# Relations' gather pass: a slot's stages over three turns, and registers loaded for two turns at once

## The chip, the cores and the metric

One core of a Trainium2 chip runs the whole program: TensorE (PE), VectorE (DVE), ScalarE (ACT), GpSimd (POOL) and SyncE (SP), each with its own queue, tied by semaphores. The metric is the device time of one execution in microseconds.

## The reference

Four graph layers run one after the other on 6250 nodes with 256 features. The change touches the last part of the last one: messages of 100,000 edges, already computed per source node and relation (`rel_table`), are summed by destination node, and every node's sum goes through gates and three small layers:

```python
    agg = jax.ops.segment_sum(msgs, dst, num_segments=n_nodes)
    gates = agg @ W_ih.T + b_ih + b_hh
    i, f, g, o = jnp.split(gates, 4, axis=-1)
    c = jax.nn.sigmoid(i) * jnp.tanh(g)
    hn = jax.nn.sigmoid(o) * jnp.tanh(c)
    x = jax.nn.relu(hn @ W1.T + b1)
    x = jax.nn.relu(x @ W2.T + b2)
    return x @ W3.T + b3
```

## The kernel before

The nodes are 49 tiles of 128, the edges (sorted by destination) 782 chunks of 128. A chunk that spans several tiles is taken once for each, so there are 830 steps. A step gathers 128 rows of `rel_table` by an indirect DMA from GpSimd (`gathers`, L864), multiplies them on TensorE by a 128x128 one-hot matrix that says which edge goes to which node of the tile (L1307, two matmuls of 256 columns), and VectorE adds the product to the tile's row of `acc` (`add_sums`, L2046). Ten steps are a turn, with units 0 to 9; there are 83 turns, each with two halves of five steps.

Gathered rows lie in four homes of five rows: two halves of `ring`, part of `tbuf`, part of `rb`. Even turns use `ring`, odd turns the other two. TensorE waits for each row in `ring`, and for all five rows in the other homes. ScalarE copies a half's five index columns to `idx_slot` (`put_indices`, L1466) once the matmuls of four halves before have left the home; GpSimd waits for that. The products go to five PSUM banks in turn, so that TensorE may be five steps ahead of VectorE's adds. VectorE makes the one-hots of a half in one instruction, half a turn ahead (`make_onehots`, L2037).

The tile numbers of the adds are data. VectorE loads them from `step_row` to registers at the start of each turn, ten at once (`step_tiles`, L2049), and two numbers of the turn's slot from `turn_row` (L2267). Such a load is in VectorE's queue, so what stands behind it waits.

Beside the steps each turn puts one finished tile, a slot, through the gates and layers. The stages of slot n, with the engine and the semaphore that the next one waits for:

- VectorE `fi_take_sums` (L1684): copy of the tile's sums to `fi_sums`, once all earlier adds are done
- TensorE `slot_T` (L943): transpose; ScalarE `slot_take_T` (L1599): copy to `hT`
- TensorE `gates_P` (L1277): four columns for i and g, two for o, four matmuls of 128 columns each; ScalarE `gates` (L1610): sigmoid and tanh, to `xb`
- VectorE `fi_cells` (L2246), ScalarE `fi_tanh` (L1603), VectorE `fi_states` (L2251)
- TensorE `layer_P` 1, 2, 3 (L1289); ScalarE `layer` 1, 2 (L1618)
- VectorE `fi_result` (L2256, L2259): adds bias and residual; SyncE loads the residual and stores the row

Each of these has one buffer. An engine's stages stand at fixed units of its turn: stages of slot i in turn i (`front`), the later ones in turn i + 1 (`back`). TensorE has the transpose at unit 1, gates from unit 3 to 8, the layers at 4, 6 and 8 of the next turn; VectorE has the copy and the cell at unit 0, the state at 2, the result at 9. VectorE's loop holds one turn, TensorE's and ScalarE's hold two. After the turns, three last slots (and a skipped loop) are put through one by one (`more_slots`).

Of the kernel before, what the change touches and what calls it, by code (L numbers as in the profile page):

```python
# [11 lines left out]
ACT = mybir.ActivationFunctionType  # L12
AX = mybir.AxisListType.X

P = 128
# [4 lines left out]
def build(nc, io, out):  # L20
# [3 lines left out]
    N, D = io["x"].shape  # L24
# [6 lines left out]
    U = 10  # L31
    HALF = U // 2
    TURNS = STEPS // U
    assert TURNS * U == STEPS
    SB = -(-(STEPS + HALF) // P)
    B = 7
# [6 lines left out]
    H2 = D // 2  # L43
    Q = D // P
# [40 lines left out]
    with ctx:  # L85
# [417 lines left out]

        def layer_count(n, unit):
            return n * len(LAYERS) + (LAYERS.index(unit) + 1)

        def more_slots(eng, reg, slot, skip, regs=None, first=0):
            eng.load([reg], left_row[0:1, 4 * T - 1:4 * T])
# [426 lines left out]
        def _(pe):  # L935
# [354 lines left out]
                    last.then_inc(sem("layer_P"), 1)  # L1290
                return f

            def edge_pass(front, back):
                pe.wait_ge(*ev("fi_params", 16 * NLOADS["fi"]))

                def turn(i, lag, r0):
                    for u in range(U):
                        if u in front:
                            front[u](i)
                        if lag > 0 and u in back:  # L1300
                            back[u](i - 1)
                        r, v = r0 + u // HALF, u % HALF
                        if r < 2 or v == 0:
                            pe.wait_ge(*ev(home(FI, r, v), landed(i * 2 + u // HALF, r)))
                        pe.wait_ge(*ev("onehot", i * U + (ONEHOTS[FI] + u + 1)))
                        pe.wait_ge(*ev("summed", i * U + (STEPS + u + 1)))
                        nc.tensor.matmul(psum[:, u % GB, 0:D], onehot[:, u, :], homes[r][:, v, 0:D],  # L1307
                                         start=True, stop=True).then_inc(sem("mm"), 1)


                for i in range(2):
                    turn(i, i, 2 * i)
                with pe.Fori(1, TURNS // 2) as i:
                    turn(i * 2, 1, 0)
                    turn(i * 2 + 1, 1, 2)
                for i in range(TURNS // 2 * 2, TURNS):
                    turn(i, 1, i % 2 * 2)
                for u in sorted(back):
                    back[u](TURNS - 1)

                def skip():
                    pe.wait_ge(*ev("layer_taken", 1 + layer_count(TURNS - 1, LAYERS[-1])))
                    pe.wait_ge(*ev("slot_taken", 1 + 2 * TURNS))
                    for n, name in enumerate(["slot_T"] + ["slot_P"] * 2 + ["layer_P"] * len(LAYERS)):
                        nc.tensor.matmul(psum[:, 7, 511 - n:512 - n], ident[:], ident[:, 0:1], start=True,
                                         stop=True).then_inc(sem(name), BY_TURNS)

                def all_of(n, *tiles):
                    for stage in (front, back):
                        for u in sorted(stage):  # L1330
                            stage[u](n)

                more_slots(pe, regs[0], all_of, skip)

            edge_pass({1: slot_T} | {3 + b: gates_P(BANK_P, (0, 2), b, "ig") for b in range(2 * Q)}
                      | {3 + 2 * Q + b: gates_P(BANK_T, (3,), b, "o") for b in range(Q)},
                      {4: layer_P("1", [(wbuf[:, q, W1_AT:W1_AT + H2], fi_state[:, q * P:(q + 1) * P]) for q in range(Q)], P),
                       6: layer_P("2", [(w2, fi_1)], P), 8: layer_P("3", [(fi_2, w3)], D)})


        @block.scalar
        def _(act):
# [278 lines left out]
            def edge_pass(idx, slot, counts):  # L1621
# [18 lines left out]
                for behind, f in slot[0] + slot[1]:  # L1640
                    if behind:
                        f(TURNS - behind)

                def skip():
                    act.wait_ge(*ev("layer_taken", 1 + layer_count(TURNS - 1, LAYERS[-1])))
                    for name, times in counts:
                        at = next(columns)
                        nc.scalar.copy(act_carrier[:, at:at + 1], part[:]).then_inc(sem(name), BY_TURNS * times)

                def all_of(n, *tiles):  # L1650
                    for now in range(2):
                        for behind, f in slot[0] + slot[1]:
                            if behind == now:
                                f(n)
# [10 lines left out]
        def _(dve):  # L1665
            V = nc.vector
            regs = [dve.alloc_register(f"dve_tile{u}") for u in range(4 * HALF)]
            slot_regs = [dve.alloc_register(f"dve_slot{n}") for n in range(2)]

            def then(ins, name, value=1):  # L1670
                ins.then_inc(sem(name), 1)
# [589 lines left out]
            def edge_pass(front, back, counts):  # L2261
                make_onehots(0, 0)
                dve.wait_ge(*ev("acc_zero", 2))

                def turn(i, last):
                    tiles = step_tiles(i * 2, 2)
                    V.load(slot_regs, turn_row[0:1, bass.ds(i * TW + READ, 2)])  # L2267
                    for u in range(U):
                        if u in front:
                            summed_at[0] = i * U + (GB + STEPS * FI + u)  # L2270
                            front[u](i, V.snap(slot_regs[0], min_val=0, max_val=SPARE), None)
                        if last and u in back:
                            back[u](i - 1, None, None)
                        if u % HALF == 0:
                            make_onehots(i * U + (u + HALF), (u + HALF) % U)
                        add_sums(i * U + u, FI, u % GB, (tiles[0] + tiles[1])[u], D)
# [6 lines left out]
                for u in sorted(back):  # L2283
                    back[u](TURNS - 1, None, None)

                def skip():
                    for name, times in counts:
                        at = next(columns)
                        V.memset(carrier[:, at:at + 1], 0.0).then_inc(sem(name), BY_TURNS * times)

                def all_of(n, *tiles):
                    for stage in (front, back):
                        for u in sorted(stage):
                            stage[u](n, *tiles)
# [30 lines left out]
```

## Time and profile before

| | us |
|---|---|
| median of 3 runs | 8223.66 (8214.58 to 8223.80) |
| profiled execution | 8218.44 |
| its span | 8216.6 |
| first gather of the relations' pass starts | 6891.28 |
| VectorE's last add of the pass starts | 8168.18 |

The span covers everything from the first to the last instruction; the profiled execution's own time is 1.8 us longer. Over the whole span TensorE is busy for 80%, VectorE 45%, ScalarE 30% and GpSimd 29%, but that is a mean over stages with different limits. The relations' pass is the last 16% of the span. Times in the rows below are microseconds from the span's start. A row of a timeline that covers several instructions ("x4") has them merged; matmuls overlap a little, so the distance from start to start is their cost.

### The profile page before, as it was taken

The page shows a single profiled execution, that of the slowest core. Times are in us where ns is not written, and L with a number is a line of the kernel's source. Part 1 is how long each engine was busy: PE and PEld are TensorE (multiplying, and loading weights), DVE is VectorE, ACT ScalarE, POOL GpSimd, SP SyncE. Part 2 cuts the span into 40 slices and gives each one's busy share as a digit, 9 for nine tenths or more (in the row PEclk, how much of TensorE's full clock was granted, in tenths as well). Part 3 has the DMA queues.
Part 4 walks back from the last instruction along what each step waited for, and adds up shares of the span by engine and source line. Part 5 has one row for each costly group of instructions (what it writes and reads, how often), then busy time and mean ns, then how long its engine had stood idle before and what let it go on. Part 6 is the DMA issues. An engine that isn't in the chain of part 4 may idle for free.

```text
span 8216.6 us, 125004 instructions
## 1 busy us (share of the span) xinstructions
PE 6600.7 (80%) x29456; PEld 4876.3 (59%) x29457; DVE 3723.3 (45%) x11036; ACT 2461.9 (30%) x6790; POOL 2395.1 (29%) x3589
## 2 busy tenths in 40 slices
PE   1777777789999999998788886499989995677676
PEld 0222222268878777776555554378877884666665
DVE  4888888801111111222677777412223333444443
ACT  0877777700000001111222221212223333222222
POOL 1111111100010001111777772000011114666664
PEclk9988889889999999998788887699999997888888
DMA  3555455487787787774333332588887772333332
GB/s 87 182 182 182 181 182 183 179 301 277 276 327 276 272 312 269 258 249 165 100 105 105 106 105 75 190 310 294 317 300 242 242 243 81 103 103 102 103 102 76
DMA packets 661160, 1591.48 MB, mean 194 GB/s; under 512 B 84103, under 2 KB 299160, under 8 KB 660825
## 3 DMA queue, kind: packets, MB, share of 16 engines
q1 hardware_dynamic: 534441, 1221.78, 41.9%
q0 software_dynamic: 126512, 366.84, 15.2%
q8 instruction: 142, 2.33, 0.1%
q14 instruction: 65, 0.53, 0.0%
HBM read 1199.09 MB, written 395.63 MB: 194 GB/s over the span
## 4 chain that ended last, share of the span: by engine, by line
PE 34%; issue 5%; DVEq 4%; DVE 3%; DMA 3%; POOL 3%; ACT 1%; SPq 0%; POOLq 0%; ACTq 0%
PE psum L1071 13%; PE psum L1307 5%; PE psum L1211 5%; PE psum L1277 3%; DVEq L2049 2%; PE psum L1199 2%; PE psum L1289 1%; POOL ring L864 1%; PE psum L1031 1%; PE psum L1187 1%; PE psum L943 1%; PE psum L1040 1%; DMA slab<-adj 1%; DMA g_own<-own_dram 1%; DMA rb<-res 1%
## 5 line engine op out<-in xcount | busy, mean ns | idle before, releaser
L1071 PE MATMUL psum<-X,slab 128*128 128x512 f32 x12495 | 3114.4, 403 | 177.9 <-DMA slab<-adj 138.5
L1071 PEld LDWEIGHTS psum<-X,slab 128*128 128x128 f32 x12495 | 2350.8, 191 | 716.2 <-DMA slab<-adj 119.7
L2046 DVE TENSOR_TENSOR acc<-acc,psum 128x264 f32 (+1 forms) x1660 | 700.3, 422 | 662.4 <-PE psum L1307 398.0
L1151 PE MATMUL psum<-hot_j,hot_key 128*128 128x392 bf16 x2348 | 670.8, 371 | 319.4 <-ACT hot_key L1410 201.0
L1925 DVE SCALAR_TENSOR_TENSOR staged<-staged,keep_all,psum 128x392 fp32r<-128x392 f32 x1174 | 727.6, 620 | 172.0 <-PE psum L1151 171.7
L1392 ACT ACTIVATE key_sq<-iota_row,edge_key 128x128 f32<-128x128 f32 x2348 | 744.9, 390 | 2.3 <-DVE staged L1861 2.3
L794 POOL DMA_DIRECT2D table<-s_tab x147 | 80.2, 546 | 2051.5 <-DVE s_tab L1893 2051.5
L1910 DVE TENSOR_SCALAR hot_j<-iota_j,edge_col 128x392 bf16<-128x392 bf16 x2348 | 643.0, 318 | 0.0
L1893 DVE TENSOR_TENSOR s_tab<-psum,s_tab 128x256 fp32r<-128x256 f32 x196 | 83.1, 424 | 1198.9 <-ACT s_tab L1353 1198.9
L763 POOL TENSOR_TENSOR ends_fold<-fold,ends_all 128x16 fp32r<-128x16 f32 x1174 | 271.0, 231 | 1186.7 <-PE psum L1161 1163.3
L1161 PE MATMUL psum<-staged,ends_fold 128*16 128x392 f32 x1174 | 559.7, 477 | 24.5 <-DVE staged L1925 1.2
L1348 ACT COPY s_hT<-psum 128x256 f32<-128x256 f32 x392 | 144.8, 369 | 1441.1 <-PE psum L943 1441.1
L1151 PEld LDWEIGHTS psum<-hot_j,hot_key 128*128 128x128 bf16 x2348 | 155.3, 105 | 676.8 <-ACT hot_key L1410 353.2
L948 PE MATMUL psum<-wbuf,s_hT 128*128 128x256 f32 (+1 forms) x2156 | 539.8, 389 | 6.5 <-ACT s_hT L1348 6.5
L864 POOL DMA_INDIRECT ring<-rel_table,idx_slot x420 | 423.7, 1009 | 231.5 <-ACT idx_slot L1466 127.7
L948 PEld LDWEIGHTS psum<-wbuf,s_hT 128*128 128x128 f32 x2156 | 427.6, 203 | 80.8 <-ACT s_hT L1348 12.1
L864 POOL DMA_INDIRECT ring<-gat_table,idx_slot x420 | 402.3, 958 | 127.8 <-issue 126.6
L943 PE MATMUL psum<-ident,hbuf 128*128 128x128 f32 x270 | 84.2, 418 | 440.6 <-DVE hbuf L1684 376.8
L1410 ACT ACTIVATE hot_key<-key_sq,ones 128x512 bf16<-128x512 f32 x587 | 416.3, 709 | 0.0
L1277 PEld LDWEIGHTS psum<-hT,wbuf 128*128 128x128 f32 x2064 | 377.2, 230 | 46.8 <-ACT hT L1599 2.6
L1277 PE MATMUL psum<-hT,wbuf 128*128 128x128 f32 x2064 | 374.1, 314 | 1.4 <-ACT hT L1599 1.4
L1948 DVE TENSOR_REDUCE g_x<-psum 128x256 f32<-128x512 f32 x245 | 149.7, 683 | 478.7 <-PE psum L1071 473.8
(351 smaller groups left out, 8346.2 us busy)
## 6 DMA issues: line engine op xcount, KB each, us to landing
slab<-adj SPq DMA_DIRECT2D x385, 1344.0 KB, 6.2
slab<-adj SPq DMA_DIRECT2D x315, 896.0 KB, 5.7
adj<-staged SPq DMA_DIRECT2D x1174, 196.0 KB, 1.9
X<-table SPq DMA_DIRECT2D x35, 1792.0 KB, 14.7
table<-s_tab POOLq DMA_DIRECT2D x147, 256.0 KB, 2.9
g_own<-own_dram POOLq DMA_DIRECT2D x35, 896.0 KB, 8.4
own_dram<-s_out POOLq DMA_DIRECT2D x147, 128.0 KB, 5.1
table<-s_tab SPq DMA_DIRECT2D x49, 256.0 KB, 2.1
```

The costliest lines, as they stand in the source:

```text
L864: nc.gpsimd.indirect_dma_start(out=to, out_offset=None, in_=tab, in_offset=bass.IndirectOffsetOnAxis(ap=idx_slot[:, r * HALF + u:r * HALF ...
L948: last = nc.tensor.matmul(ps[:, 0:n], s_hT[:, q, :], w(q), start=(q == 0), stop=(q == Q - 1))
L1071: last = nc.tensor.matmul(sums_of(j), slab[:, c % SLABS, u, j * P:(j + 1) * P], X[:, d, :], start=(d == 0), stop=(d == KT - 1))
L1151: last = nc.tensor.matmul(psum[:, s % 4, 0:J], hot_key[:, s // 2 % 4, s % 2, h, :], hot_j[:, s % 4, h, :], start=(h == 0), stop=(h == 1))
L1161: nc.tensor.matmul(psum[0:FOLD, BANK_DEG, 0:J], ends_fold[:, s % 4, :], staged[:, s % AT_ONCE, :], start=static and t * BUILD + s == 0, st ...
L1211: nc.tensor.matmul(psum[:, v, 0:GW], onehot[:, r * HALF + v, :], homes[r][:, v, :], start=True, stop=True).then_inc(sem("mm"), 1)
L1277: last = nc.tensor.matmul(psum[:, bank, b * P:(b + 1) * P], wbuf[:, q, at:at + P], hT[:, q, :], start=(q == 0), stop=(q == Q - 1))
L1392: last = nc.scalar.activation(key_sq[:, m % 3, s % 2, h, :], iota_row[:], ACT.Square, bias=edge_key[:, h, bass.ds(t * BUILD + s, 1)], scal ...
L1410: nc.scalar.activation(hot_key[:, m % 4, :, :, :], key_sq[:, m % 3, :, :, :], ACT.Relu, bias=ones[:, 0:1], scale=-2.0).then_inc(sem("hot_k ...
L1910: V.tensor_scalar(hot_j[:, s % 4, h, :], iota_j[:], edge_col[:, h, bass.ds(n, 1)], None, op0=ALU.is_equal).then_inc(sem("hot_j"), 1)
L1925: V.scalar_tensor_tensor(out=staged[:, s % AT_ONCE, :], in0=staged[:, (s - 1) % AT_ONCE, :].bitcast(F32), scalar=keep_all[:, bass.ds(n, 1) ...
L2046: V.tensor_tensor(a, a, psum[:, bank, 0:w], ALU.add).then_inc(sem("summed"), 1)
```

## The change

A slot's stages stand in one list per engine with a place `at`; the place's tens are the turns by which the stage is behind, its ones the unit. Before, the places ran to the end of the second turn; now they run into the third. VectorE's loop holds two turns and loads 20 tile numbers and a run of five slot numbers (of which it uses the first and the last) for both. ScalarE has its stages at units too, with the indices put at units 4 and 9.

```diff
+        def at_unit(stages, i, u):
+
+            for at, stage in stages:
+                behind, unit = divmod(at, U)
+                n = i - behind if behind else i
+                if unit == u and not (isinstance(n, int) and not 0 <= n < TURNS):
+                    yield n, stage
+
+        def after_turns(stages, *args):
+
+            for i in range(TURNS, TURNS + 3):
+                for u in range(U):
+                    for n, stage in at_unit([s for s in stages if s[0] // U], i, u):
+                        stage(n, *args)
...
-            edge_pass({1: slot_T} | {3 + b: gates_P(BANK_P, (0, 2), b, "ig") for b in range(2 * Q)}
-                      | {3 + 2 * Q + b: gates_P(BANK_T, (3,), b, "o") for b in range(Q)},
-                      {4: layer_P("1", [(wbuf[:, q, W1_AT:W1_AT + H2], fi_state[:, q * P:(q + 1) * P]) for q in range(Q)], P),
-                       6: layer_P("2", [(w2, fi_1)], P), 8: layer_P("3", [(fi_2, w3)], D)})
+            edge_pass([(4, slot_T)] + [(6 + b, gates_P(BANK_P, (0, 2), b, "ig")) for b in range(2 * Q)]
+                      + [(U + b, gates_P(BANK_T, (3,), b, "o")) for b in range(Q)]
+                      + [(U + 5, layer_P("1", [(wbuf[:, q, W1_AT:W1_AT + H2], fi_state[:, q * P:(q + 1) * P]) for q in range(Q)], P)),
+                         (U + 8, layer_P("2", [(w2, fi_1)], P)), (2 * U + 2, layer_P("3", [(fi_2, w3)], D))])
...
-                    for h in range(2):
-                        for behind, f in slot[h]:
-                            if not isinstance(i, int) or i >= behind:
-                                f(i - behind)
-                        if not isinstance(i, int) or 2 * i + 4 + h < HALVES:
+                    for u in range(U):
+                        for n, stage in at_unit(stages, i, u):
+                            stage(n)
+                        h = u // HALF
+                        if u % HALF == HALF - 1 and (not isinstance(i, int) or 2 * i + 4 + h < HALVES):
                             put_indices(i * 2 + (4 + h), at + h, FI, idx)
...
-            edge_pass(idx_rel, ([(1, fi_tanh), (0, slot_take_T)],
-                                [(1, layer("1", fi_1, b_1)), (0, gates("ig", BANK_P, ((0, ACT.Sigmoid, fi_i), (2, ACT.Tanh, fi_g)))),
-                                 (1, layer("2", fi_2, b_2)), (0, gates("o", BANK_T, ((3, ACT.Sigmoid, fi_o),)))]),
+            edge_pass(idx_rel, [(HALF, slot_take_T), (U, gates("ig", BANK_P, ((0, ACT.Sigmoid, fi_i), (2, ACT.Tanh, fi_g)))),
+                                (U + 1, gates("o", BANK_T, ((3, ACT.Sigmoid, fi_o),))), (U + 2, fi_tanh),
+                                (U + HALF + 1, layer("1", fi_1, b_1)), (U + HALF + 3, layer("2", fi_2, b_2))],
...
+                def turns(i, count):
+
+                    tiles = step_tiles(i * 2, 2 * count)
+                    V.load(slot_regs[0:(count - 1) * TW + 1], turn_row[0:1, bass.ds(i * TW + READ, (count - 1) * TW + 1)])
+                    for m in range(count):
+                        turn(i + m, tiles[2 * m] + tiles[2 * m + 1], slot_regs[m * TW])
...
-                turn(0, False)
-                with dve.Fori(1, TURNS) as i:
-                    turn(i, True)
+                turns(0, 1)
+                turns(1, 2)
+                with dve.Fori(1, TURNS // 2) as i:
+                    turns(i * 2 + 1, 2)
...
-            edge_pass({0: fi_take_sums}, {0: fi_cells, 2: fi_states, 9: fi_result},
+            edge_pass([(0, fi_take_sums), (U + 1, fi_cells), (U + 4, fi_states), (2 * U + 4, fi_result)],
```

TensorE in turn 1, the first with rows in `tbuf`, before (L943 is the transpose of the sums, L1277 a gate column, L1289 a layer, L1307 a ring step):

```order
L1307 MATMUL psum<-tbuf,onehot 128x256
L943 MATMUL psum<-ident,hbuf 128x128 x2
L1307 MATMUL psum<-tbuf,onehot 128x256 x2
L1277 MATMUL psum<-hT,wbuf 128x128 x2
L1307 MATMUL psum<-tbuf,onehot 128x256
L1277 MATMUL psum<-hT,wbuf 128x128 x2
L1289 MATMUL psum<-hbuf,wbuf 128x128 x2
```

And after (the same lines are now L959, L1293, L1305 and L1321):

```order
L1293 MATMUL psum<-hT,wbuf 128x128 x2
L1321 MATMUL psum<-tbuf,onehot 128x256
L1293 MATMUL psum<-hT,wbuf 128x128 x2
L1321 MATMUL psum<-tbuf,onehot 128x256 x3
L959 MATMUL psum<-ident,hbuf 128x128 x2
L1321 MATMUL psum<-tbuf,onehot 128x256
L1305 MATMUL psum<-hbuf,wbuf 128x128 x2
```

The transpose stands behind four ring steps and two gate columns of the slot before, instead of behind one step; layer 1 stands one step behind it.

VectorE from the head of its loop, before (L1684 is the copy of the sums, L2246 the cell, L2037 the one-hots, L2046 an add):

```order
L2049 TENSOR_LOAD step_row
L2267 ISA
L2267 TENSOR_LOAD turn_row
L2271 ISA
L1684 ISA [waits summed]
L1684 TENSOR_SCALAR hbuf<-acc 128x256
L2245 ISA
L2246 TENSOR_TENSOR xb<-xb 128x256 [waits slot_taken]
L2037 ISA
L2037 TENSOR_TENSOR onehot<-iota_row,node_loc 128x640
L2043 REGISTER_ALU
L2045 ISA [waits summed,mm]
```

And the same head after, in a loop of two turns (L1692 is the copy, L2045 the one-hots, L2053 and L2054 the add):

```order
L2057 TENSOR_LOAD step_row
L2276 ISA
L2276 TENSOR_LOAD turn_row
L2284 ISA
L1692 ISA [waits summed]
L1692 TENSOR_SCALAR hbuf<-acc 128x256
L2045 ISA
L2045 TENSOR_TENSOR onehot<-iota_row,node_loc 128x640
L2051 REGISTER_ALU
L2053 ISA [waits summed,mm]
```

The loads stay ahead of the copy, once per two turns; the cell goes behind the first add. Four adds, the state and the result follow one another behind it:

```order
L2258 REGISTER_ALU [waits fi_tanh]
L2259 TENSOR_TENSOR hbuf<-xb 128x256 [waits slot_taken]
L2262 ISA
L2264 TENSOR_TENSOR xb<-psum,pbuf 128x256 [waits slot_out,layer_P]
L2265 REGISTER_ALU
L2267 TENSOR_TENSOR tbuf<-xb,rb 128x256 [waits slot_res,layer_taken]
```

This stands at unit 4 of VectorE after the change (L2259 is the state, L2264 and L2267 the result); before, the state was at unit 2 and the result at unit 9.

## Rows read from the trace of the kernel before

**Rows 1.** Busy us and instruction counts by stretch in the relations' gather pass
```profile
7000.00:7200.00 200.00, 139.65 (x705) 122.83 (x703) 93.70 (x224) 45.52 (x157) 131.31 (x132) 0.84 0.36 103
...
7400.00:7600.00 200.00, 139.08 (x702) 122.63 (x702) 93.42 (x223) 45.34 (x156) 131.98 (x131) 0.84 0.36 103
```

**Rows 2.** Waits of the steady stretch, 7000 to 8100 us: total, times, longest
```profile
DVE hbuf L1684 <- issue: 241.7, 72, 3.4
```

**Rows 3.** Chain of waits over two turns: start, length, what (q: an engine's sequencer)
```profile
7384.70 2.51 DVEq L2049
...
7398.52 0.45 PE psum L1307 x2
...
7399.10 0.09 DVE acc L2046
...
7400.59 2.52 DVEq L2049
...
7403.24 0.51 DVEq L2267
...
7415.41 2.54 DVEq L2049
```

**Rows 4.** VectorE around the start of a turn: start, length, instruction, idle before it
```profile
7400.23 0.41 DVE L2046 TENSOR_TENSOR acc<-acc,psum 128x256 f32 x1
7404.01 0.29 DVE L1684 TENSOR_SCALAR hbuf<-acc 128x256 f32 x1 [3.36 <-issue]
7404.22 0.42 DVE L2246 TENSOR_TENSOR xb<-xb 128x256 f32<-128x256 f32 x1
7404.55 0.82 DVE L2037 TENSOR_TENSOR onehot<-iota_row,node_loc 128x640 f32<-128x640 f32 x1
7405.29 0.41 DVE L2046 TENSOR_TENSOR acc<-acc,psum 128x256 f32 x1
```

**Rows 5.** TensorE in the same turn
```profile
7404.43 0.68 PE L943 MATMUL psum<-ident,hbuf 128*128 128x128 f32 x2 [4.62 <-DVE hbuf L1684]
...
7409.43 0.61 PE L1277 MATMUL psum<-hT,wbuf 128*128 128x128 f32 x4
7409.88 0.60 PE L1307 MATMUL psum<-rb,onehot 128*128 128x256 f32 x2
7410.31 0.61 PE L1277 MATMUL psum<-hT,wbuf 128*128 128x128 f32 x4
```

**Rows 6.** Stretches between two idle ones; the ninth figure is the granted clock
```profile
7388.50:7394.30 5.80, 5.77 (x21) 5.21 (x22) 2.90 (x7) 0.79 (x2) 3.38 (x4) 0.51 0.42 124
7394.30:7399.40 5.10, 5.10 (x34) 4.74 (x33) 2.63 (x6) 2.51 (x9) 2.94 (x3) 1.00 0.16 47
7404.40:7408.20 3.80, 3.77 (x13) 3.28 (x14) 2.48 (x6) 0.79 (x2) 2.89 (x4) 0.55 0.40 121
7408.20:7414.20 6.00, 6.00 (x42) 5.64 (x41) 3.03 (x7) 2.50 (x9) 3.41 (x4) 1.00 0.26 79
```

**Rows 7.** Waits of the attention layer's gather stage, 4000 to 4900 us
```profile
DVE acc L2046 <- issue: 166.2, 36, 4.6
```

**Rows 8.** VectorE at the end of the pass
```profile
8168.18 0.41 DVE L2046 TENSOR_TENSOR acc<-acc,psum 128x256 f32 x1
...
8168.63 0.43 DVE L2246 TENSOR_TENSOR xb<-xb 128x256 f32<-128x256 f32 x1
```

**Rows 9.** TensorE at the end of the pass
```profile
8170.02 0.71 PE L1289 MATMUL psum<-hbuf,wbuf 128*128 128x128 f32 x4 [2.69 <-DVE hbuf L2251]
...
8172.14 0.93 PE L1289 MATMUL psum<-hT,hbuf 128*128 128x256 f32 x2 [0.46 <-ACT hbuf L1618]
```

**Rows 10.** A stretch of the attention layer's gather stage
```profile
4200.00:4400.00 200.00, 160.92 (x775) 114.93 (x775) 147.37 (x434) 43.17 (x155) 152.49 (x157) 0.84 0.39 106
```

**Rows 11.** GpSimd in the turn of rows 4
```profile
7404.80 1.39 POOL L864 DMA_INDIRECT ring<-rel_table,idx_slot  x1 [0.30 <-issue]
7406.49 0.95 POOL L864 DMA_INDIRECT ring<-rel_table,idx_slot  x1 [0.30 <-issue]
```

More of the change, by code:

```diff
@@ L33, in build @@
     TURNS = STEPS // U
+    assert TURNS % 2 == 1
     assert TURNS * U == STEPS
@@ L1291, in layer_P, with edge_pass, turn @@
                 return f
-            def edge_pass(front, back):
+            def edge_pass(stages):
                 pe.wait_ge(*ev("fi_params", 16 * NLOADS["fi"]))
-                def turn(i, lag, r0):
+                def turn(i, r0):
                     for u in range(U):
[L1298 to L1301, printed above, removed]
+                        for n, stage in at_unit(stages, i, u):
+                            stage(n)
                         r, v = r0 + u // HALF, u % HALF
@@ L1311, in edge_pass @@
                 for i in range(2):
-                    turn(i, i, 2 * i)
+                    turn(i, 2 * i)
                 with pe.Fori(1, TURNS // 2) as i:
-                    turn(i * 2, 1, 0)
-                    turn(i * 2 + 1, 1, 2)
+                    turn(i * 2, 0)
+                    turn(i * 2 + 1, 2)
                 for i in range(TURNS // 2 * 2, TURNS):
-                    turn(i, 1, i % 2 * 2)
-                for u in sorted(back):
-                    back[u](TURNS - 1)
+                    turn(i, i % 2 * 2)
+                after_turns(stages)
                 def skip():
@@ L1619, in layer, with edge_pass @@
                 return f
-            def edge_pass(idx, slot, counts):
+            def edge_pass(idx, stages, counts):
                 for n in range(4):
@@ L1625, in turn @@
                 def turn(i, at):
-                    for h in range(2):
-                        for behind, f in slot[h]:
-                            if not isinstance(i, int) or i >= behind:
-                                f(i - behind)
-                        if not isinstance(i, int) or 2 * i + 4 + h < HALVES:
+                    for u in range(U):
+                        for n, stage in at_unit(stages, i, u):
+                            stage(n)
+                        h = u // HALF
+                        if u % HALF == HALF - 1 and (not isinstance(i, int) or 2 * i + 4 + h < HALVES):
                             put_indices(i * 2 + (4 + h), at + h, FI, idx)
@@ L1639, in edge_pass @@
                     turn(i, i % 2 * 2)
-                for behind, f in slot[0] + slot[1]:
-                    if behind:
-                        f(TURNS - behind)
+                after_turns(stages)
                 def skip():
@@ L1650, in all_of @@
                 def all_of(n, *tiles):
[L1651 to L1654, printed above, removed]
+                    for at, stage in stages:
+                        stage(n)
                 more_slots(act, left, all_of, skip)
-            edge_pass(idx_rel, ([(1, fi_tanh), (0, slot_take_T)],
-                                [(1, layer("1", fi_1, b_1)), (0, gates("ig", BANK_P, ((0, ACT.Sigmoid, fi_i), (2, ACT.Tanh, fi_g)))),
-                                 (1, layer("2", fi_2, b_2)), (0, gates("o", BANK_T, ((3, ACT.Sigmoid, fi_o),)))]),
+            edge_pass(idx_rel, [(HALF, slot_take_T), (U, gates("ig", BANK_P, ((0, ACT.Sigmoid, fi_i), (2, ACT.Tanh, fi_g)))),
+                                (U + 1, gates("o", BANK_T, ((3, ACT.Sigmoid, fi_o),))), (U + 2, fi_tanh),
+                                (U + HALF + 1, layer("1", fi_1, b_1)), (U + HALF + 3, layer("2", fi_2, b_2))],
                       (("fi_tanh", 1), ("slot_hT", 1), ("slot_taken", 2), ("layer_taken", 2)))
@@ L1667, in _ @@
             regs = [dve.alloc_register(f"dve_tile{u}") for u in range(4 * HALF)]
-            slot_regs = [dve.alloc_register(f"dve_slot{n}") for n in range(2)]
+            slot_regs = [dve.alloc_register(f"dve_slot{n}") for n in range(TW + 1)]
             def then(ins, name, value=1):
@@ L2259, in fi_result, with edge_pass, turn @@
                 V.tensor_tensor(tbuf[:, 0, 0:D], fi_3, rb[:, 0, :], ALU.add).then_inc(sem("fi_y"), 1)
-            def edge_pass(front, back, counts):
+            def edge_pass(stages, counts):
                 make_onehots(0, 0)
                 dve.wait_ge(*ev("acc_zero", 2))
-                def turn(i, last):
-                    tiles = step_tiles(i * 2, 2)
-                    V.load(slot_regs, turn_row[0:1, bass.ds(i * TW + READ, 2)])
+                def turns(i, count):
[3 more added lines that the diff above has]
+                        turn(i + m, tiles[2 * m] + tiles[2 * m + 1], slot_regs[m * TW])
+                def turn(i, tiles, read):
                     for u in range(U):
-                        if u in front:
+                        for n, stage in at_unit(stages, i, u):
                             summed_at[0] = i * U + (GB + STEPS * FI + u)
-                            front[u](i, V.snap(slot_regs[0], min_val=0, max_val=SPARE), None)
-                        if last and u in back:
-                            back[u](i - 1, None, None)
+                            stage(n, V.snap(read, min_val=0, max_val=SPARE), None)
                         if u % HALF == 0:
                             make_onehots(i * U + (u + HALF), (u + HALF) % U)
-                        add_sums(i * U + u, FI, u % GB, (tiles[0] + tiles[1])[u], D)
-                turn(0, False)
-                with dve.Fori(1, TURNS) as i:
-                    turn(i, True)
+                        add_sums(i * U + u, FI, u % GB, tiles[u], D)
+                turns(0, 1)
+                turns(1, 2)
+                with dve.Fori(1, TURNS // 2) as i:
+                    turns(i * 2 + 1, 2)
                 dve.wait_ge(*ev("summed", GB + STEPS * GATHERS))
                 summed_at[0] = GB + STEPS * GATHERS
-                for u in sorted(back):
-                    back[u](TURNS - 1, None, None)
+                after_turns(stages, None, None)
                 def skip():
@@ L2291, in all_of @@
                 def all_of(n, *tiles):
-                    for stage in (front, back):
-                        for u in sorted(stage):
-                            stage[u](n, *tiles)
+                    for at, stage in stages:
+                        stage(n, *tiles)
                 more_slots(V, regs[0], all_of, skip, regs[1:3])
-            edge_pass({0: fi_take_sums}, {0: fi_cells, 2: fi_states, 9: fi_result},
+            edge_pass([(0, fi_take_sums), (U + 1, fi_cells), (U + 4, fi_states), (2 * U + 4, fi_result)],
                       tuple((name, 1) for name in ("fi_sums", "fi_cell", "fi_state", "fi_y", "layer_taken")))
```

5 lines of the change are left out of this document (2 added, 3 removed).

## The prediction

> **What bounds the kernel now.** The change touches only the last stage, the relations' gather pass: 83 turns of ten steps. The busy shares by stretch [rows 1] come first: in every 200 us of it TensorE is busy for about 140 us, GpSimd for 131, VectorE for 93. Nobody is full, so the pass is bound by a chain of waits. The totals of waits [rows 2] name it: once a turn (72 times) VectorE is idle for up to 3.4 us without any releaser ("issue"), ahead of its copy of a slot's sums (hbuf L1684). GpSimd waits for indices too, but these follow the matmuls. The chain of waits [rows 3] says what VectorE does in those 3.4 us: after the turn's last add its queue loads registers, 2.52 us for the ten tile numbers (L2049) and 0.51 us for two slot numbers (L2267). From that add (7400.23) to the copy of the sums (7404.01) it is 3.78 us [rows 4], and 0.42 us later TensorE starts the transpose of the sums (L943), for which it sat idle 4.62 us [rows 5]. The loads start at 7384.70, 7400.59 and 7415.41: two turns take **30.71 us**.
>
> After each such wait TensorE runs at its lower level (1.2 GHz), for 5.8 us in one turn and 3.8 us in the next, then at 2.4 GHz (granted 0.51 and 0.55, then 1.00) [rows 6]. A turn's matmuls are thus worth 5.8/2 + 5.1 = 8.0 us at the upper level (the other turn 3.8/2 + 6.0 = 7.9). At that level, start to start [rows 5], a ring step is 0.43 us and one gate column 0.45.
>
> **The change part by part.**
>
> *Register loads for two turns at once.* A load costs 0.25 us per register (2.52/10, 0.51/2), with no fixed part to speak of. Before, two turns load 2 x (10 + 2) = 24 registers; after, 20 + 5 = 25 (the slot numbers lie four apart and are read as one run of five). Nothing is saved: 6.0 us become 6.3. But one turn of the pair has no stall, and the other has all of it. The gather stage of the attention layer, which loads 20 registers at once, shows what such a load looks like: 36 idle stretches of 4.6 us at VectorE [rows 7]. So in the loading turn, add to copy is 3.78 + 13 x 0.25 = 7.0 us. The Trainium skill's page DMA: Bandwidth & Descriptors (Latency and other measured facts) gives a register load from memory a floor of about 0.6 us, which unrolling amortizes. By that, two loads fewer per pair would save some 1.2 us, an estimate from that page. The row speaks against it: two registers took 0.51 us, less than the floor.
>
> *Stages spread over three turns.* TensorE's work stays the same in number; it gets something to do before the sums come: four ring steps, two gate columns of o and layer 3 of older slots, 4 x 0.43 + 2 x 0.45 + 0.43 = 3.05 us. Against it, layer 1 (unit 5) now needs VectorE's state of unit 4, and the bank that VectorE frees with the first half of its result, behind four adds.
>
> Walk of a **loading turn**, from its predecessor's last add as 0. The matmul before an add ends 0.13 us earlier (7398.97 to 7399.10) [rows 3], so TensorE works until 2.9 and idles. VectorE copies the sums at 7.0, transpose at 7.4 (+0.42). VectorE goes on: one-hots 7.2 (+0.21), first add 7.95 (+0.74), cell 8.3 (+0.34, as from cell to one-hots) [rows 4]. Adds 2 to 4 wait for one another: 0.45 us from an add to what waits for it at the end of the pass [rows 8], with the address step between I take 0.5 (bounds 0.34 and 0.57); state 10.0, result 10.35 to 10.77, layer 1 on TensorE at 10.85. The tanh on ScalarE between cell and state lies beside the adds, 1.7 us long. Transpose and step 5 fill only 1.3 us of 7.4 to 10.85, so TensorE has two idle stretches. The rest of the turn is 5 steps, 4 gate columns, layer 1 (as many matmuls as a column) and layer 2 (half as many): 5 x 0.43 + 5 x 0.45 + 0.22 = 4.6 us at the upper level: end at 15.45.
>
> Walk of the **other turn**, from its predecessor's last matmul: sums at 0.7, no wait at the transpose (3.05); VectorE keeps pace with the steps, state at 3.8, result 4.2 to 4.6, layer 1 at 4.65 where TensorE could have been there at 3.75; + 4.6 = 9.25. The result leaves the turn's end, where two adds of it (0.9 us) stood before the last one.
>
> Sum of the pair at the upper level: 15.45 + 0.13 + 9.25 = 24.85 us. To it comes the low level. That it falls I take as sure: at the end of the pass it fell in a stretch in which TensorE worked on and off, after 2.7 us of idleness (two matmuls of 256 columns took 0.93 us there, a ring step's two take 0.43) [rows 9]. It comes back after 3.8 to 5.8 us of unbroken work; if that counts from layer 1 on, the mean of 4.8 us costs 2.4. **Pair 27.3 us**; with 3.8 or 5.8 and the bounds of the adds, 26.3 to 28.1.
>
> *Indices ahead.* ScalarE puts a half turn's indices after fewer stages, still behind the matmuls that free the buffer. GpSimd's waits are off the path in this case, and stay as small ones: this part is costed at nothing, covered by four buffered halves; without that cover it costs what the next item gives.
>
> *What is late next: GpSimd.* A gather costs GpSimd 0.95 us and 0.30 of issue; in the attention stage it never lacks indices and starts 157 in 200 us [rows 10], 1.274 each. In the relations 131.31/132 + 0.30 = 1.295 (131.98/131 gives 1.307) [rows 1]. Twenty per pair: **25.5 to 26.1 us**. That lies under 27.3, so it is not reached, but close. The difference lies in gathers of up to 1.39 us [rows 11], beside VectorE's one-hots (7404.55) [rows 4].
>
> *The end.* The last turn leaves more behind: two gate columns, layer 3 and a result of the slot before, 0.9 + 0.43 + 0.9, partly beside other work: +2 us.
>
> Total: turns 0 and 1 are fed by the first gathers; 81 turns remain, 40.5 pairs x (30.71 - 27.3) = 138 us, less 2: the profiled execution's 8218.4 becomes **8082 us**. The median of the runs shown lies 5.2 us above that execution, and one run 3.9 below; I leave that in the range. Own range of this case, pairs of 26.3 to 28.1: 8042 to 8115.
>
> **The rivals.**
>
> *GpSimd is the bound.* If TensorE's level is back soon after layer 1 because the transpose and a step worked already at 7.4, the pair by TensorE is 24.85 to 25.9 and GpSimd's 25.5 to 26.1 decides: 8218.4 + 2 - 40.5 x (5.2 to 4.6) = **8010 to 8034**. For it: the attention stage runs at just this rate with 4.6 us holes in VectorE's work. Against: two idle stretches instead of one.
>
> *A shared port makes gathers slower.* If a gather beside one-hots must wait for all of them (0.82 us) instead of the 0.44 it loses now (1.39 against 0.95) [rows 11], four a pair make 20 x 1.25 + 4 x 0.82 = 28.3 us: 8220 - 40.5 x 2.4 = 8123. The Trainium skill's page SBUF — State Buffer (SBUF: two separate sides) says that VectorE and GpSimd lock a shared port pair against each other for a whole instruction. Here the one-hots are as many as before, and the measured loss is half of it.
>
> *The level stays low* (slower). TensorE's new stops, at the transpose and at layer 1 of one turn and 0.9 us at layer 1 of the other, break up each run of work before the upper level returns. Then the loading turn takes 10.85 + 9.2, the other 2 x 8.2: 36.5 us a pair, + 40.5 x 5.8 = **8455**. It decides against the change from 2 x (30.71 - 24.85) = 11.7 us of low work a pair; the rows show 5.8 as the longest.
>
> *Nothing gained.* The stages wait for one another as before, since all units of a slot still hang on one copy of the sums: two stalls in the loading turn eat what the free turn gains, pair 30 to 31: 8190 to 8230. For it: the loads' sum is unchanged. Against: the free turn's 9.25 has no wait over 1 us.
>
> **How the numbers follow.** Forecast 0.58; GpSimd's bound 0.25; port 0.03; a loading turn heavier than walked (pair 28.1 to 30, 8115 to 8190) 0.04; the loads having a fixed part after all (pair 1 us shorter, within the forecast's range) 0.02; nothing gained 0.04; level low 0.04. The range reaches from the lower end of GpSimd's bound to just past the forecast's upper end: 8010 to 8122. A measurement of this kernel tells 0.2% (16 us) from no change; faster 0.92, same 0.03 (most of "nothing gained"), slower 0.05.
>
> **What the profile of the changed kernel would show.** Loads of 5.0 and 1.25 us in the chain, once per two turns; TensorE's transpose waiting some 4.5 us every second turn and hardly in the other; a wait of layer 1 on VectorE, 2 us and 0.9 us; turns in turn of about 18 and 9.3 us. GpSimd with waits for indices of 1 to 2 us a pair: then TensorE's chain decides; with none: GpSimd does. The forecast fails if the granted clock in the pass lies under 0.75 (low level all through), or if loads of 20 registers take as little as those of ten.

## The result, and the profile after

| | before | after |
|---|---|---|
| median of the runs | 8221.06 us (8 runs, 8213.06 to 8225.63) | 8041.69 us (8 runs, 8036.92 to 8046.41) |
| ratio, 95% interval | | 0.9783, 0.9772 to 0.9794 |
| profiled execution | 8218.4 us | 8048.79 us, span 8047.0 |

The changed kernel is 2.2% faster, by 179 us; forecast were 8082 us, with a range of 8010 to 8122. The range held; the sum behind it missed by 40 us, and the profile after is not the one that the forecast described. Busy time by stretch of the relations' pass, columns as in [rows 1]:

```profile
7000.00:7200.00 200.00, 150.10 (x828) 130.38 (x828) 110.10 (x261) 53.14 (x183) 153.70 (x153) 0.89 0.41 119
7200.00:7400.00 200.00, 146.70 (x804) 127.11 (x803) 106.57 (x255) 52.08 (x180) 153.75 (x152) 0.88 0.41 119
```

GpSimd starts 152 or 153 gathers in 200 us instead of 131 or 132, and TensorE's granted clock is 0.88 to 0.89 instead of 0.84. The waits of 900 us of the pass (7000 to 7900; total, times, longest), which answer to [rows 2]:

```profile
DVE hbuf L1692 <- issue: 217.9, 39, 6.2
...
PE psum L1321 <- DMA tbuf<-rel_table,idx_slot: 168.6, 35, 5.3
...
POOL ring L880 <- issue: 87.1, 286, 0.3
...
PE psum L1305 <- DVE xb L2264: 65.9, 68, 1.3
...
POOL ring L880 <- ACT idx_slot L1478: 16.4, 54, 0.3
```

GpSimd's only gap is the 0.30 us of issue; where it names indices, the gap is the same 0.30. TensorE's long wait, once per two turns, is for the rows of tbuf, not for VectorE's sums. From 7400 to 7430 us the chain of waits lies wholly on GpSimd, where [rows 3] had VectorE's loads:

```profile
7413.66 1.53 POOL ring L880
7415.19 0.30 issue
7415.49 0.95 POOL tbuf L880
7416.44 0.30 issue
```

Over 7000 to 7850 us the chain has 39% on gathers and 29% on TensorE's matmuls: it leaves GpSimd where a gap names indices, though no such gap is longer than the 0.30. In 900 us there are 685 gathers, 1.314 us each: 26.3 us for the twenty of two turns (a *pair* from here on), against 30.71 before. Single pairs take 25.4 to 27 us, by the copies of sums; the one below is of the longer ones (7424.69 to 7451.62, 26.93 us). TensorE at the start of a loading turn, to be set against [rows 5] (start, length, idle before it and its releaser):

```profile
7423.47 1.19 PE L1321 MATMUL psum<-tbuf,onehot 128*128 128x256 f32 x2 [5.12 <-DMA tbuf<-rel_table,idx_slot]
7424.46 1.06 PE L1293 MATMUL psum<-hT,wbuf 128*128 128x128 f32 x4
...
7428.52 0.38 PE L959 MATMUL psum<-ident,hbuf 128*128 128x128 f32 x2
...
7430.07 0.71 PE L1305 MATMUL psum<-hbuf,wbuf 128*128 128x128 f32 x4 [0.74 <-DVE xb L2264]
```

It stops 5.12 us ahead of step 0. VectorE's copy of the sums stands at 7424.69 after 6.20 us of loads, so the stall lies beside this wait, and the transpose (L959) waits for nothing.

### The profile page after: what moved, and what is told of

It reads as the page before. It is cut to its first block, busy times and chain, and to the rows that moved or that the text cites. A ratio compares the mean times of both kernels' runs of the same rounds, so it can differ in the third digit from the quotient of the medians.

```text
span 8047.0 us, 124725 instructions
## 1 busy us (share of the span) xinstructions
PE 6530.5 (81%) x29456; PEld 4802.0 (60%) x29457; DVE 3725.1 (46%) x11036; ACT 2459.7 (31%) x6790; POOL 2399.4 (30%) x3589
## 4 chain that ended last, share of the span: by engine, by line
PE 26%; POOL 9%; issue 7%; DMA 4%; DVE 3%; ACT 1%; DVEq 1%; SPq 0%; POOLq 0%; ACTq 0%
PE psum L1087 13%; POOL ring L880 5%; PE psum L1227 3%; POOL tbuf L880 3%; PE psum L1321 2%; POOL rb L880 1%; PE psum L1215 1%; PE psum L1047 1%; PE psum L1293 1%; PE psum L1056 1%; DMA slab<-adj 1%; DMA tbuf<-rel_table,idx_slot 1%; DMA g_own<-own_dram 1%; PE psum L1203 1%; DMA rb<-res 1%
## 5 line engine op out<-in xcount | busy, mean ns | idle before, releaser
L2054 DVE TENSOR_TENSOR acc<-acc,psum 128x264 f32 (+1 forms) x1660 | 700.5, 422 | 492.9 <-PE psum L1321 225.8
L880 POOL DMA_INDIRECT ring<-rel_table,idx_slot x420 | 441.8, 1052 | 127.8 <-issue 108.3
L1293 PEld LDWEIGHTS psum<-hT,wbuf 128*128 128x128 f32 x2064 | 334.9, 206 | 33.1 <-ACT hT L1611 2.6
L1293 PE MATMUL psum<-hT,wbuf 128*128 128x128 f32 x2064 | 335.7, 290 | 1.4 <-ACT hT L1611 1.4
L1321 PE MATMUL psum<-tbuf,onehot 128*128 128x256 f32 x410 | 173.8, 537 | 197.9 <-DMA tbuf<-rel_table,idx_slot 197.9
```

The costliest lines, as they stand in the source:

```text
L880: nc.gpsimd.indirect_dma_start(out=to, out_offset=None, in_=tab, in_offset=bass.IndirectOffsetOnAxis(ap=idx_slot[:, r * HALF + u:r * HALF ...
L1293: last = nc.tensor.matmul(psum[:, bank, b * P:(b + 1) * P], wbuf[:, q, at:at + P], hT[:, q, :], start=(q == 0), stop=(q == Q - 1))
L2054: V.tensor_tensor(a, a, psum[:, bank, 0:w], ALU.add).then_inc(sem("summed"), 1)
```

## The experiments

Two theories. **G**: GpSimd's gathers bound the changed kernel, and VectorE's stall lies beside them. **C**: the chain through VectorE's stall and TensorE bounds it, as forecast. All ratios are to the kernel before in the same runs; the changed kernel stands at 0.9783.

**Shorter transfers.** In both kernels, gathers of half the rows:

```diff
+    few = P if g == GAT or isinstance(n, int) and n < 6 else P // 2
-    out=to, ... ap=idx_slot[:, ...]
+    out=to[0:few], ... ap=idx_slot[0:few, ...]
```

> The changed kernel, but in the relations' pass each gather after the sixth half turn fetches 64 of the 128 rows (the other rows stay as they were, so this part of the computation is left out). Theory G (GpSimd's queue of gathers now bounds the pass): a shorter gather shortens the pass until the chain through VectorE's load and TensorE decides; with a pair of turns at 24.9 to 26 us in place of 26.3, 7990 to 8035 us, and GpSimd shows waits for indices again. Theory C (the chain of VectorE's load, its adds and TensorE bounds it): within 0.2% of 8042. If a gather's price on GpSimd does not go by its rows, both give no change, and the mean of a gather (1.06 us now) tells so.

> The kernel before with the same edit (gathers of 64 rows after the sixth half turn; that part of the computation is left out). Both theories hold the kernel before to be bound by the chain of VectorE's loads, so both expect no change: 8205 to 8230 us, though gathers get shorter. A gain of over 30 us would say that GpSimd had a hand in it already.

After: 8050.5 us, ratio 0.9791 (0.9764 to 0.9817). Before: 8230.96, 0.9995 (0.9986 to 1.0005). No change beyond the intervals in either. A stretch of the changed kernel's run and the row of its gathers (busy, mean ns) say why this does not tell G from C:

```profile
7000.00:7200.00 200.00, 152.33 (x828) 131.99 (x828) 109.14 (x261) 53.25 (x183) 153.35 (x154) 0.88 0.25 70
```
```profile
L881 POOL DMA_INDIRECT ring<-rel_table,idx_slot x343 | 364.6, 1063 | 104.6 <-issue 96.0 <-ACT idx_slot L1487 8.5
```

The traffic falls from 119 to 70 GB/s, the gather stays at 1.06 us on the ring. So transfers don't bound the pass, and a gather's price on GpSimd is the same with 64 rows as with 128.

**The parts of the change.** Stages spread with the old loads (ten and one registers each turn); the new loads with the stages in their old places; the indices put behind the stages:

```diff
-    turns(i * 2 + 1, 2)
+    turns(i * 2 + 1, 1)
+    turns(i * 2 + 2, 1)
```

> The changed kernel, but with the registers loaded each turn (10 and 1) instead of 20 and 5 for two turns: the stages' places and the indices stay as changed. Theory G: the stalls of 3.5 us a turn lie beside GpSimd's gathers like the one of 6.2, the time stays at 8035 to 8050 us, and the loads for two turns bring nothing of their own. Theory C: two stalls instead of one, TensorE falls to its lower level twice a pair, 27 to 28 us a pair: 8070 to 8110.

> The kernel before, but with the registers loaded for two turns at once (20 and 5): stages and indices stay in their old places. The prediction held the loads to save nothing of their own (24 registers against 25). Then TensorE idles 7.9 us in one turn and about 1 us in the other instead of 4.6 in both, and falls to the lower level once: pair 29 to 30.5, 8150 to 8215 us. If the stages' places matter little, this alone reaches 8042 to 8100.

```diff
-    h = u // HALF
-    if u % HALF == HALF - 1 and ...
+    for h in ([0, 1] if u == U - 1 else []):
         put_indices(i * 2 + (4 + h), at + h, FI, idx)
```

> The changed kernel, but ScalarE puts the indices of both half turns at the turn's end, behind its stages (copy of the transposed sums, layers 1 and 2), instead of each behind its half turn: the third part of the change undone, and a little more. The prediction held this part to be worth nothing. Theory G: GpSimd is the bound and buffers of four halves run nearly empty, but the indices lie ready two halves ahead; what counts is whether an index comes later than the gather could start. In the changed kernel the put of a loading turn's first half then waits for layer 2 some 7 us later, less than the 13 us that two halves of gathers take: no change, 8035 to 8050 us. If instead GpSimd shows waits for indices of over 1 us a pair, the time grows by these, 40 us per us of a pair, or passes into the regime of VectorE's stall, 8075 to 8120.

Stages alone: 8121.82 us, ratio 0.986 (0.9844 to 0.9877), 27.85 us a pair by VectorE's copies of sums (7402.02 to 7429.87). In these runs the kernel before took 8235.42, so this answers to some 8106 above (0.986 x 8221): outside G's 8035 to 8050 and within C's 8070 to 8110. With two stalls a pair the chain decides, and GpSimd waits for indices again. Loads alone: 8140.65 us, ratio 0.9879 (0.9862 to 0.9895), 28.1 us (64 copies in 900 us), a larger gain than the 8150 to 8215 us expected. Indices late: 8044.44 us, ratio 0.9784 (0.977 to 0.9797): this part is worth nothing. The two others bring 1.4% and 1.2% alone and 2.2% together. The loads alone leave TensorE's wait at the transpose as long as it was, 8.9 us a pair (a total of 285.2 us in 900 us) against some 9.2 before (twice the 4.62 of [rows 5]). What falls is TensorE's busy time, from 0.70 x 30.71 = 21.4 us a pair [rows 1] to 135.3/200 x 28.1 = 19.0 us: one long stop a pair (7.83 us ahead of 7418.79) and a short one (1.41 ahead of 7430.19). Behind the long one the granted clock is 0.50 for 3.0 us, behind the short one 1.00. Spread stages alone cut the waits instead: 0.9 us at each transpose and 2.6 at each layer 1, 6.9 us a pair.

**Fewer gathers.**

```diff
-    for u in range(HALF):
+    for u in range(HALF if g == GAT else HALF - 1):
```

> The changed kernel, but in the relations' pass GpSimd issues four gathers per half turn instead of five, and the fifth step multiplies the fourth's rows again (the fifth steps' rows are left out of the computation). Halving the rows did not shorten a gather (1.06 us on the ring before and after the edit), so this takes away whole gathers: 16 per pair, 21.0 us by 1.31. Theory G (GpSimd's gathers bound the changed kernel): the pass falls to the chain of VectorE and TensorE, 24.9 to 26.0 us a pair in place of 26.3: 7985 to 8030 us, and GpSimd waits for indices again. Theory C (that chain bounds it already): within 0.2% of the changed kernel, ratio to the kernel before 0.977 to 0.980.

8075.97 us, ratio 0.9827 (0.9812 to 0.9842): a fifth of GpSimd's work is gone, and the kernel is 0.4% *slower* than the changed one. Neither theory said so. VectorE's copies of sums, then TensorE in a loading turn:

```profile
7400.10 0.29 DVE L1692 TENSOR_SCALAR hbuf<-acc 128x256 f32 x1 [6.20 <-issue]
7411.84 0.29 DVE L1692 TENSOR_SCALAR hbuf<-acc 128x256 f32 x1 [0.15 <-DVE acc L2054]
7427.39 0.29 DVE L1692 TENSOR_SCALAR hbuf<-acc 128x256 f32 x1 [6.20 <-issue]
```
```profile
7400.52 0.69 PE L959 MATMUL psum<-ident,hbuf 128*128 128x128 f32 x2 [4.16 <-DVE hbuf L1692]
7401.00 1.06 PE L1321 MATMUL psum<-tbuf,onehot 128*128 128x256 f32 x2
7404.00 1.22 PE L1305 MATMUL psum<-hbuf,wbuf 128*128 128x128 f32 x4 [1.94 <-DVE xb L2264]
...
7415.73 0.71 PE L1305 MATMUL psum<-hbuf,wbuf 128*128 128x128 f32 x4 [0.92 <-DVE xb L2264]
```

This is the forecast's pair: 27.29 us, 4.16 us at the transpose, 1.94 and 0.92 at layer 1. It exists, but where rows come *early*. TensorE's named stops add up to the same in the pairs shown: 4.16 + 1.94 + 0.92 = 7.0 us a pair here, 5.12 + 0.74 + 1.16 = 7.0 in the changed kernel (1.16 is layer 1 of the other turn, at 7412.90). What differs is the work at the lower level. Stretches from the stop to the return of the upper level and from there to the next stop (the ninth figure is the granted clock), of the changed kernel and of this run:

```profile
7423.40:7428.40 5.00, 4.93 (x14) 4.15 (x15) 2.18 (x6) 1.04 (x3) 3.78 (x5) 0.51 0.37 104
7428.40:7445.20 16.80, 14.90 (x96) 13.04 (x94) 12.04 (x29) 4.92 (x18) 13.14 (x13) 1.00 0.43 124
```
```profile
7400.50:7408.40 7.90, 5.94 (x20) 4.87 (x21) 5.47 (x13) 1.19 (x4) 4.01 (x5) 0.50 0.32 95
7408.40:7423.60 15.20, 14.28 (x90) 12.63 (x88) 8.32 (x20) 5.70 (x20) 8.98 (x9) 0.99 0.31 92
```

With late rows TensorE stops ahead of step 0, then has 4.93 us of unbroken work (four steps, o, layer 3), and is at the upper level when layer 1 comes. With early rows that work is done before the stop. What is left behind it is broken by layer 1's wait, and the level returns after 7.9 us. These two pairs differ by 0.36 us (26.93 and 27.29), and TensorE's busy time in them by 0.39 (19.83 and 20.22). Over 900 us it is the same picture: 19.5 us busy and 6.9 of named waits a pair in the changed kernel, 20.3 and 7.0 here, with a granted clock of 0.89 and 0.81.

**Shorter one-hots.** The gathers of 1.53 to 1.56 us lie beside VectorE's one-hots. Five short compares in their place:

```diff
-    V.tensor_tensor(onehot[:, u:u + HALF, :], iota_row..., node_loc..., ALU.is_equal)...
+    for k in range(HALF):
+        V.tensor_scalar(onehot[:, u + k, :], iota_row[:], node_f[:, bass.ds(step + k, 1)], None, op0=ALU.is_equal)...
```

> The changed kernel, but VectorE makes the one-hots of five steps by five compares of 128 columns with one number per partition (numbers widened to float32 once, ahead of the pass) instead of one compare of 640 columns with two inputs. The traces show gathers of up to 1.56 us in place of 0.95 where they start inside a 640-column one-hots, as long as this still runs. Theory G: a gather can lose at most what is left of a 128-column compare (some 0.2 us by the copies of sums: 0.29 us for 256 columns), the mean gather falls from 1.01 to 0.95 to 0.97, pairs shorten by 0.5 to 1.3 us: 7988 to 8022 us. Theory C: the gathers get shorter, the time does not: 8035 to 8050. If the short compares lock GpSimd out as long together as the long one did, the gathers stay as long.

8080.39 us, ratio 0.9833 (0.9819 to 0.9846). The gathers get shorter as expected (0.95 us on the ring), and the kernel slower than the changed one, which neither theory had. The waits of TensorE from 6800 to 7000 us, the pass's start, and then from 7000 to 7200 show the passage from one regime (rows late) to the other (rows early):

```profile
PE psum L1321 <- DMA ring<-rel_table,idx_slot: 22.5, 1, 22.5
...
PE psum L1321 <- DMA tbuf<-rel_table,idx_slot: 14.0, 4, 5.1
...
PE psum L959 <- DVE hbuf L1692: 2.9, 1, 2.9
```
```profile
PE psum L959 <- DVE hbuf L1692: 30.2, 7, 4.3
```

In all these runs the pass begins with rows late (22.5 us until the first ones). Here GpSimd is quick enough to get ahead; from 7000 us on the stop is at the transpose, 27.3 us a pair (33 pairs in 900 us). The price is another than with four gathers: TensorE is busy for 19.5 us a pair at a granted clock of 0.88, as in the changed kernel, and the whole loss lies in longer waits, 7.8 us a pair instead of 6.9. Part of it is the compares' own: five take 1.06 to 1.15 us (one compare took 0.82), and layer 1 waits 1.8 us on average instead of 1.4 with four gathers (1.0 in the changed kernel).

**A longer stall.** Unused registers, loaded in addition:

```diff
+    V.load(extra_regs, step_row[0:1, ...])
```

> The changed kernel, but VectorE loads ten more registers (never used) per two turns: 2.5 us more in the stall of the loading turn, 8.7 us instead of 6.2. Theory G: the stall lies beside GpSimd's gathers and TensorE's wait for rows, which is 5.1 us a pair, so the time stays within 0.3% (8035 to 8060 us). Theory C: 2.5 us on the path of each of 40 pairs: 8130 to 8145.

> The kernel before with five more registers (never used) loaded per turn: 1.25 us more in each turn's stall, 2.5 us per two turns as in the run with ten more registers of the changed kernel. Both theories hold this stall to be on the kernel's path here: 82 turns by 1.25 us, 8310 to 8330 us, ratio 1.011 to 1.014.

8049.17 us, ratio 0.9794 (0.9779 to 0.9809), and 8222.86 us, 1.0001 (0.9991 to 1.001). Both are inconclusive. The chain of the second holds the ten tile numbers (L2050) and the slot numbers (L2268), and no third load ahead of the copy (L1685): the added loads are not in the program that ran, so this says nothing on G or C.

```profile
7413.35 2.51 DVEq L2050
...
7416.00 0.51 DVEq L2268
...
7416.78 0.05 issue
7416.83 0.30 DVE hbuf L1685
```

**No stall.** The loads one by one, each behind an add, for the next turn; the same with the short compares; and the same with four gathers:

```diff
-    tiles = step_tiles(i * 2, 2 * count)
     ...
     add_sums(i * U + u, FI, u % GB, tiles[u], D)
+    V.load([to[u]], step_row[0:1, bass.ds(i * U + (U + u), 1)])
```

> The changed kernel, but VectorE loads the next turn's ten tile numbers one by one, each behind an add, and the slot number behind the ninth: no stall of 6.2 us is left, the registers are the same in number. What the runs so far say: there are two regimes. With rows late (the changed kernel, 26.1 us a pair) TensorE's one long wait is for rows, 5.2 us; with rows early (four gathers, one-hots by step, 27.3 us a pair) it is for VectorE's stall, 4.2 us at the transpose and up to 2.7 at layer 1. Theory G: in the changed kernel GpSimd's gathers decide and the stall lies beside the wait for rows, so taking the stall away gives nothing while the gathers stay as long: 8025 to 8050 us. Theory C (the stall is still part of the path): 25 us a pair or less, under 8000 us.

> Loads spread over the turn as in the run of that name, and one-hots by five short compares. In the run with short compares alone gathers took 0.95 us on ring homes and the pass fell into the regime of VectorE's stall (8080 us). Theory G: with no stall to fall into, the pass follows GpSimd: 20 gathers by 0.96 + 0.30, 25.1 to 25.4 us a pair in place of 26.1 to 26.3, 7990 to 8015 us, below both kernels. Theory C: no shorter than the run with loads spread alone.

> Loads spread over the turn, and four gathers per half turn instead of five (the fifth step multiplies the fourth's rows again; those rows are left out of the computation). With no stall and 16 gathers a pair (20.0 to 21.0 us) theory G expects the pass to follow GpSimd or, where TensorE is longer, TensorE: its busy time in the runs so far is 19.4 to 20.2 us a pair. 20 to 22.5 us a pair, 7800 to 7900 us. Without a bound by gathers (theory C) it comes out like the run with loads spread alone.

Loads spread: 8017.75 us, ratio 0.9753 (0.9739 to 0.9766). With short compares: 7995.6 us, 0.9726 (0.9713 to 0.9739), the best of both kernels and all runs here that compute everything. With four gathers: 7833.21 us, 0.9533 (0.9518 to 0.9547). The gathers of 7000 to 7800 us in the first, and a stretch of the last:

```profile
L880 POOL DMA_INDIRECT ring<-rel_table,idx_slot x313 | 310.0, 990 | 95.3 <-issue 89.9 <-ACT idx_slot L1478 5.5
L880 POOL DMA_INDIRECT rb<-rel_table,idx_slot x155 | 156.0, 1006 | 47.2 <-issue 47.2
L880 POOL DMA_INDIRECT tbuf<-rel_table,idx_slot x155 | 146.6, 946 | 47.2 <-issue 39.0 <-ACT idx_slot L1478 8.2
```
```profile
7000.00:7200.00 200.00, 165.41 (x1029) 145.67 (x1028) 137.63 (x323) 66.00 (x228) 153.94 (x152) 1.00 0.43 124
```

With no stall to fall into, the first two follow GpSimd: it never pauses for more than its 0.30 us, TensorE waits for rows (126.8 us of 900 in the first, 64.6 in the second), and each gains about what its gathers get shorter by. A gather takes 0.983 us on average with the loads spread (612.6 us / 623), 0.956 with short compares too (608.1 us / 636); with 0.30 of issue, twenty take 25.7 and 25.1 us. From 8041.7 us at 26.3 us a pair, 40.5 pairs give 8017 and 7993 us; measured were 8018 and 7996. In the third, sixteen gathers by 200/152 us are 21.05 us, which gives 7829 against 7833, but that is the length of a pair whatever bounds it. GpSimd does not pause there either, yet TensorE waits for rows for only 2.8 us of 800, and 48% of the chain from 7000 to 7800 us lies on TensorE's matmuls and 13% on VectorE's spread loads. So which of the two sets the time with four gathers is open. Theory G's own figure for the first (8025 to 8050) missed the 0.6 us a pair by which its gathers are shorter (0.983 against 692.8 us / 685 = 1.011), the one-hots now meeting them at other moments.

## Why the prediction was right in its range and wrong in its cause

*What bounded the kernel before.* The stall and the low level behind it: taking one of the two stalls away or covering both with other work brings 1.2% and 1.4%. That no third thing bound it was to be tested by the longer stall, and stays untested.

*The loads.* 25 registers at 0.25 us were to be 6.25 us (5.0 and 1.25): they take 4.47 and 1.17, and VectorE is idle for 6.20 in all. From add to copy it is 6.6 us (7418.07 to 7424.69; forecast 7.0). "Nothing is saved" holds nearly: two turns of 2.52 and 0.51 were 6.06 us, 25 registers are 5.64. What loading once for two turns gains is one fall of TensorE's level instead of two, which the sum had counted, as 2.4 us of a pair instead of 4.8.

*The two walks.* In the run with four gathers they hold almost to the digit: pair 27.29 us (27.3), transpose 4.16 us (some 4.5), layer 1 1.94 and 0.92 (2 and 0.9), the level back 4.4 us after layer 1 starts (4.8).

*The step that failed* is "That lies under 27.3, so it is not reached", of GpSimd's 25.5 to 26.1 us. It took the two limits as independent, the longer of which decides, and so walked the loading turn with its rows at hand ("TensorE works until 2.9 and idles"). But the pass starts with rows late: TensorE waits 5.12 us ahead of step 0, beside VectorE's loads, and the steps that the walk put ahead of the stop come behind it and bring the level back. In this order of things the chain needs no more than 26.3 us, GpSimd never gets ahead, and the kernel stays there. The sum's 27.3 us a pair was thus 26.3, and 8082 us was 8042. So the rival *GpSimd is the bound* (0.25) came true, in a pair in which the level is back sooner, which was its condition, but through the place of the stop. This order is read from traces; no run changed it alone. That the start decides which regime holds is likewise not shown: the run with short compares also starts with rows late and then leaves that regime, and a pass started with full buffers was not tried.

*A size:* a gather costs 1.314 us with its issue, not 1.275 to 1.305, so that rival's own 8010 to 8034 lies some 8 us low. 8218.4 + 2 - 40.5 x (30.71 - 26.3) = 8042, the measured median. The forecast's own range (8042 to 8115) was touched at its edge, by another mechanism: that was luck. The stated range went below that only for this rival's sake.

*Indices* were costed at nothing: putting them late changed nothing, 0.9784 against 0.9783. The sign named for them decided rightly: no waits for indices, so GpSimd is the bound.

*The shared port* did not make a gather wait for all of a one-hots. The level did not stay low (0.88 to 0.90 in the pass).

## What to carry to other kernels

Two limits of nearly equal length are not to be compared as fixed numbers: which wait came first in a turn went with what it hid and with the clock level of the work behind it, and a queue that started empty held the better order in one run and lost it in another. Here less work on the bounding engine made the kernel slower until the other chain's stall was gone. Register loads that lie in one block between two dependent instructions are a stall; spread one by one behind the adds they took 0.29 us each and lay in the chain ahead of layer 1, which waited 1.4 us on average instead of 1.0; no cost of that is seen in the time while GpSimd was the bound.

## What the runs showed of the hardware

A gather that starts inside a one-hots loses what is left of it, and no more. The changed kernel, GpSimd and then VectorE:

```profile
7403.89 1.55 POOL L880 DMA_INDIRECT ring<-rel_table,idx_slot  x1 [0.30 <-issue]
...
7409.49 1.36 POOL L880 DMA_INDIRECT ring<-rel_table,idx_slot  x1 [0.30 <-issue]
```
```profile
7403.80 0.82 DVE L2045 TENSOR_TENSOR onehot<-iota_row,node_loc 128x640 f32<-128x640 f32 x1
...
7409.22 0.81 DVE L2045 TENSOR_TENSOR onehot<-iota_row,node_loc 128x640 f32<-128x640 f32 x1
```

The first gather starts when 0.73 us of the one-hots are left and takes 0.60 us more than 0.95; the second has 0.54 us left and takes 0.41 more. A gather that starts 0.3 us ahead of one (7457.52, against one-hots at 7457.84) takes its 0.94. The Trainium skill's page SBUF — State Buffer (SBUF: two separate sides) says that of a VectorE instruction with two inputs in SBUF and a GpSimd one that reads SBUF, whichever starts first holds the shared port pair for its whole instruction. The trace agrees where the one-hots are first: the gather waits for the rest, less 0.13 us. It does not agree where the gather is first: that one-hots takes 0.82 us as ever, and over 900 us (count, busy us, mean ns, idle us ahead of them) none is seen held up, though gathers run for 77% of that time:

```profile
L2045 DVE TENSOR_TENSOR onehot<-iota_row,node_loc 128x640 f32<-128x640 f32 x137 | 111.9, 817 | 0.0
```

The prediction's rival had taken the loss as the whole 0.82 us.

Half the rows do not make a gather shorter: 1063 ns on the ring with 64 rows, 1055 (358.6 us / 340) in the changed kernel.
